# Turning the row maxima in one instruction, and the reciprocal of the softmax sums on another engine

**Profiler page.** The page is one execution under the profiler, slowest core; times in us unless marked ns, Lnnn a source line. Parts: engine busy times, 40 slices in busy tenths (PEclk is TensorE's granted clock), DMA queues, the critical chain, the costliest instruction groups (busy, mean ns, idle before and its releaser), DMA issues.

```text
span 914.2 us, 21120 instructions
## 1 busy us (share of the span) xinstructions
PE 864.4 (95%) x7068; PEld 375.2 (41%) x7068; DVE 788.4 (86%) x1092; ACT 652.3 (71%) x1251; POOL 153.9 (17%) x529
## 2 busy tenths in 40 slices
PE   6999988999999989999999999999999999999997
PEld 4666654333333323333333333333333333333655
DVE  3777789999999979999999999999999999941765
ACT  3555521788888858888888878888888888887442
POOL 6243311011111101111111111111111111111220
PEclk9999985999999989999999999999999999999999
DMA  3224320000000000000000100000000000000011
GB/s 102 75 65 133 95 96 24 20 29 28 27 25 27 26 27 25 26 26 25 25 24 25 32 30 31 28 25 24 24 24 24 26 25 27 3 2 1 24 35 35
DMA packets 25185, 31.84 MB, mean 35 GB/s; under 512 B 2864, under 2 KB 17968, under 8 KB 25136
## 3 DMA queue, kind: packets, MB, share of 16 engines
q1 hardware_dynamic: 24448, 30.58, 10.7%
q10 hardware_dynamic: 688, 0.59, 0.3%
HBM read 21.73 MB, written 8.39 MB: 33 GB/s over the span
## 4 chain that ended last, share of the span: by engine, by line
PE 85%; DVE 9%; issue 4%; ACT 1%; DMA 0%; POOL 0%; DVEq 0%; ACTq 0%
PE bank L954 33%; PE bank L967 29%; DVE m_neg L738 5%; PE wide L859 5%; PE bank L870 5%; PE wide L860 4%; PE wide L919 4%; DVE o_s L761 2%; PE bank L884 1%; PE bank L895 1%; PE bank L885 1%; PE bank L887 1%; PE bank L848 1%; PE bank L877 1%; DMA x_n<-x 0%
## 5 line engine op out<-in xcount | busy, mean ns | idle before, releaser
L592 ACT ACTIVATE probs<-bank 128x512 f32<-128x512 f32 x1024 | 556.1, 595 | 151.8 <-PE bank L954 96.6
L738 DVE TENSOR_REDUCE m_neg<-wide 128x1 f32<-128x1024 f32 x512 | 606.5, 1208 | 30.7 <-PE wide L919 29.8
L954 PE MATMUL bank<-q_op,k_op 64*128 64x512 f32 x1024 | 389.0, 453 | 4.3 <-issue 4.3
L919 PE MATMUL wide<-k_op,q_op 60*128 60x512 f32 x1024 | 384.3, 459 | 5.0 <-DVE m_neg L738 4.8
L967 PE MATMUL bank<-probs,v 128*32 128x256 f32 x4096 | 329.2, 393 | 25.0 <-DVE o_s L761 25.0
L954 PEld LDWEIGHTS bank<-q_op,k_op 64*128 64x128 f32 x1024 | 157.2, 187 | 222.9 <-ACT probs L592 200.1
L967 PEld LDWEIGHTS bank<-probs,v 128*32 128x32 f32 x4096 | 81.8, 108 | 210.3 <-ACT probs L592 156.3
L919 PEld LDWEIGHTS wide<-k_op,q_op 60*128 60x128 f32 x1024 | 156.1, 190 | 21.9 <-DVE m_neg L738 19.2
L655 DVE SCALAR_TENSOR_TENSOR gated<-th,wide 128x512 f32<-128x512 f32 x48 | 32.6, 679 | 48.1 <-ACT th L540 47.8
L440 POOL COPY v<-v_all 128x72 f32 (+1 forms) x32 | 8.0, 251 | 316.5 <-PE bank L967 316.5
L540 ACT ACTIVATE th<-wide 128x512 f32<-128x512 f32 x48 | 28.5, 595 | 45.8 <-PE wide L860 45.7
(11 more groups left out here) (84 smaller groups left out, 407.8 us busy)
## 6 DMA issues: line engine op xcount, KB each, us to landing
q_op<-q_spill SPq DMA_DIRECT2D x64, 128.0 KB
k_op<-k_spill SPq DMA_DIRECT2D x128, 64.0 KB
q_spill<-q_p SPq DMA_DIRECT2D x8, 512.0 KB, 3.6
x_n<-x SPq DMA_DIRECT2D x8, 256.0 KB, 2.9
x_r<-x SPq DMA_DIRECT2D x8, 256.0 KB, 3.3
k_spill<-k_p SPq DMA_DIRECT2D x8, 256.0 KB, 4.2
out<-out_c SPq DMA_DIRECT2D x8, 256.0 KB, 2.3
q_op<-m_rows SPq DMA_DIRECT2D x64, 16.0 KB
```

Source lines behind the costliest of these rows:

```text
L592: act.activation(probs[:, i % 2, g, 4 * half:4 * half + 4, :].rearrange("p t s -> p (t s)"), t_b[(4 * i + q) % 3][:, :], ACT.Exp, scale=SM ...
L738: dve.tensor_reduce(m_neg[:, par, g, st:st + 1], wide[g][:, :], AX.X, ALU.max, negate=True).then_inc(a_used, 1)
L919: i = mm(wide[g][:, 512 * half:512 * half + 512], q_op[rows, slot, P * st:P * st + P], k_op[rows, slot, 512 * half:512 * half + 512], star ...
L954: mm(t_b[idx % 3][:, :], k_op[rows, u, P * i:P * i + P], q_op[rows, u, 512 * half:512 * half + 512], start=True, stop=True).then_inc(t_rea ...
```

**Starting point.**

- median of 3 runs: 918.17 us (912.25 to 925.78)
- the profiled execution: 916.06 us, span 914.2 us
- TensorE busy: 864.4 us (95%)
- VectorE busy: 788.4 us (86%)
- ScalarE busy: 652.3 us (71%)
- GpSimd busy: 153.9 us (17%)
- mean granted TensorE clock: 0.975 of full
- chain that ended last: PE 85%, DVE 9%, issue 4%, ACT 1%

**Reference program.**

```python
scores = jnp.einsum('bsnd,btnd->bnst', q4, k4) * scale
probs = jax.nn.softmax(scores, axis=-1)
a_dot = jnp.einsum('bnst,btnd->bsnd', probs, v4)
...
a_mem = (num / den).reshape(B, S, QH, D_HEAD)
...
out = (a_dot * (1.0 - w) + a_mem * w).reshape(B, S, D_MODEL)
```

**Patch.** The maxima's parts are turned by one instruction over 128 partitions in place of four over 32; its result lies in four blocks of partitions, so eight transfers per pair take the place of two (the first pair keeps the old form). The maxima run five tiles ahead in place of four; three tiles of pair 1 are done before the loop in place of four, and each of the loop's first two steps does two. The turn stands before tile 4's maxima in place of between the two of tile 5. The reciprocal of the sums goes from VectorE to GpSimd, as a power with exponent -1, and GpSimd splits the maxima before it adds the attention.

```diff
--- before.py
+++ after.py
@@ -37,7 +37,8 @@
 HALF = P // GROUP
 MAXROW = HALF - MPARTS
 SLOTS = 4
-LEAD = 4
+LEAD = 5
+START = 3
 LN_EPS = 1e-5
 FFN_SCALE = 1.0 / 127.0
 TANH_SCALE = 0.5 * FFN_SCALE
@@ -49,7 +50,8 @@
 MSTEPS = 6
 SQ = 32
 BLOCKS = P // SQ
-MLOADS = GROUP
+MLOADS = GROUP * BLOCKS
+MFIRST = GROUP
 
 
 def build(nc, x, wq, wk, wv, memory, memory_norm, memory_weight, wg_t, wu_t, wd_t, out):
@@ -118,11 +120,11 @@
         m_hi, m_mid = sb("m_hi", [P, GROUP, TILES], bf16), sb("m_mid", [P, GROUP, TILES], bf16)
         m_res = sb("m_res", [P, GROUP, TILES])
         m_parts = sb("m_parts", [P, GROUP, MPARTS, TILES])
-        m_rows = sb("m_rows", [SQ, GROUP, P])
+        m_rows, m_first = sb("m_rows", [P, GROUP, SQ]), sb("m_first", [SQ, GROUP, P])
         probs = sb("probs", [P, 2, GROUP, TILES, P])
         v9 = sb("v9", [P, 2, TILES, VPAD])
         o_s = sb("o_s", [P, 2, GROUP, TILES, SQ])
-        r_sum = sb("r_sum", [P, 2, GROUP, TILES])
+        r_sum, neg_16 = sb("r_sum", [P, GROUP, TILES]), sb("neg_16", [P, GROUP, TILES])
         r_mix = sb("r_mix", [P, GROUP, TILES])
         omw_16 = sb("omw_16", [P, GROUP, TILES])
         o_n = sb("o_n", [P, GROUP, TILES, DH])
@@ -161,8 +163,8 @@
         a_ready, a_used, m_split, m_turned, m_in = (
             sem(n) for n in ("a_ready", "a_used", "m_split", "m_turned", "m_in"))
         t_ready, p_ready, pv_done = (sem(n) for n in ("t_ready", "p_ready", "pv_done"))
-        v9_ready, o_sb, o_rec, o_norm, xm_added = (
-            sem(n) for n in ("v9_ready", "o_sb", "o_rec", "o_norm", "xm_added"))
+        v9_ready, o_sb, o_norm, xm_added = (
+            sem(n) for n in ("v9_ready", "o_sb", "o_norm", "xm_added"))
         stored = [sem("stored0"), sem("stored1")]
         waits_passed = sem("waits_passed")
         CREDIT = 16
@@ -244,6 +246,12 @@
         def ahead(i):
 
             return (1, i + LEAD) if i + LEAD < TILES else (2, i + LEAD - TILES)
+
+        def tiles_ahead(first, u, i):
+
+            if first and u == 0 and i < LEAD - START:
+                return [(1, START + 2 * i), (1, START + 2 * i + 1)]
+            return [ahead(i)]
 
 
         @block.sync
@@ -323,7 +331,12 @@
                 sp.wait_ge(m_turned, at(1, K, 1))
                 for g in range(GROUP):
                     rows = q_op[HALF * g + MAXROW:HALF * g + MAXROW + MPARTS, slot, :].bitcast(f32)
-                    sp.dma_start(rows.rearrange("a (t s) -> a t s", t=TILES), m_rows[:, g, :]).then_inc(m_in, 16)
+                    if isinstance(K, int) and K == 0:
+                        sp.dma_start(rows.rearrange("a (t s) -> a t s", t=TILES), m_first[:, g, :]).then_inc(m_in, 16)
+                    else:
+                        rows = rows.rearrange("a (t b i) -> a t b i", b=BLOCKS, i=SQ)
+                        for b in range(BLOCKS):
+                            sp.dma_start(rows[:, :, b, :], m_rows[SQ * b:SQ * b + SQ, g, :]).then_inc(m_in, 16)
 
             m_to_operand(0, 0)
             for h in range(2):
@@ -366,6 +379,7 @@
                 pool.sem_inc(spilled[h], CREDIT)
             pool.memset(neg_half[:, :], -0.5)
             pool.memset(neg_one[:, :], -1.0)
+            pool.memset(neg_16[:, :, :], -1.0)
             pool.memset(mem_s[:, :], 0.0)
             pool.memset(norm_s[:, :], 0.0).then_inc(zeroed, 1)
             pool.memset(ident[:, :], 0.0)
@@ -444,13 +458,15 @@
 
             def add_attention(J, par):
 
-                wait_alone(pool, o_rec, at(1, J, 1))
-                pool.tensor_tensor(r_mix[:, :, :], r_sum[:, par, :, :], omw_16[:, :, :], ALU.mult).then_inc(o_norm, 1)
-                wait_alone(pool, o_norm, at(2, J, 1))
+                wait_alone(pool, o_sb, at(1, J, 1))
+                pool.tensor_tensor(r_sum[:, :, :], o_s[:, par, :, :, DH], neg_16[:, :, :], ALU.pow).then_inc(o_norm, 1)
+                wait_alone(pool, o_norm, at(3, J, 1))
+                pool.tensor_tensor(r_mix[:, :, :], r_sum[:, :, :], omw_16[:, :, :], ALU.mult).then_inc(o_norm, 1)
+                wait_alone(pool, o_norm, at(3, J, 2))
                 pool.tensor_tensor(o_n[:, :, :, :], o_s[:, par, :, :, 0:DH],
                                    r_mix[:, :, :].unsqueeze(3).broadcast_to([P, GROUP, TILES, DH]), ALU.mult
                                    ).then_inc(o_norm, 1)
-                wait_alone(pool, o_norm, at(2, J, 2))
+                wait_alone(pool, o_norm, at(3, J, 3))
                 for g in range(GROUP):
                     dst = xm[:, bass.ds(J, 1), :, DH * g:DH * g + DH].rearrange("p a t d -> p (a t) d")
                     i = pool.tensor_tensor(dst, dst, o_n[:, g, :, :], ALU.add)
@@ -469,10 +485,10 @@
                         values(J + 1, (u + 1) % 2)
                     if last and u == SLOTS - 1:
                         gather_x2(1, 0)
+                    if not (last and u == SLOTS - 1):
+                        split_max(J + 1, (u + 1) % 2)
                     if not (first and u == 0):
                         add_attention(J - 1, (u - 1) % 2)
-                    if not (last and u == SLOTS - 1):
-                        split_max(J + 1, (u + 1) % 2)
 
                     if last and u in AHEAD_CHUNK:
                         ffn_scale(f3, *AHEAD_CHUNK[u])
@@ -746,12 +762,15 @@
             def turn_max(K):
 
                 dve.wait_ge(m_split, at(MSTEPS, K, MSTEPS))
-                if not (isinstance(K, int) and K == 0):
-                    dve.wait_ge(m_in, at(16 * MLOADS, K, 0))
-                for b in range(BLOCKS):
-                    i = dve.transpose(m_rows[:, :, SQ * b:SQ * b + SQ],
-                                      m_parts[SQ * b:SQ * b + SQ, :, :, :].rearrange("p g a t -> p g (a t)"))
-                i.then_inc(m_turned, 1)
+                if isinstance(K, int) and K == 0:
+                    for b in range(BLOCKS):
+                        i = dve.transpose(m_first[:, :, SQ * b:SQ * b + SQ],
+                                          m_parts[SQ * b:SQ * b + SQ, :, :, :].rearrange("p g a t -> p g (a t)"))
+                    i.then_inc(m_turned, 1)
+                    return
+                dve.wait_ge(m_in, at(16 * MLOADS, K, 16 * (MFIRST - MLOADS)))
+                dve.transpose(m_rows[:, :, :].rearrange("p g i -> p (g i)"),
+                              m_parts[:, :, :, :].rearrange("p g a t -> p (g a t)")).then_inc(m_turned, 1)
 
             def turn_sums(J, par):
 
@@ -776,10 +795,6 @@
                 do(proj_residues, pair, h, -1)
                 do(proj_moments, pair, h, 0)
 
-            def reciprocals(J, par):
-                dve.wait_ge(o_sb, at(1, J, 1))
-                dve.reciprocal(r_sum[:, par, :, :], o_s[:, par, :, :, DH]).then_inc(o_rec, 1)
-
 
             chunk_loop(dve, phase1)
             before, last = (CHUNKS // 2 - 1, 0), (CHUNKS // 2 - 1, 1)
@@ -793,7 +808,7 @@
             first_maxima(8, 10)
             memory_read(*last)
             first_maxima(10, 2 * TILES)
-            for st in range(LEAD):
+            for st in range(START):
                 row_maxima(1, 1, st)
                 if st == 0:
                     turn_max(0)
@@ -802,18 +817,18 @@
                 for u in range(SLOTS):
                     J = it * SLOTS + u
                     for i in range(TILES):
-                        n, st = ahead(i)
+                        n, st = tiles_ahead(first, u, i)[0]
                         maxima = not without_maxima(last, u, i)
                         if i == 1 and not (first and u == 0):
                             turn_sums(J - 1, (u - 1) % 2)
+                        if i == 4 and not (last and u == SLOTS - 1):
+                            turn_max(J + 1)
                         if maxima:
                             row_maxima(J + n, (u + n) % 2, st, [0])
-                        if i == 2 and not (first and u == 0):
-                            reciprocals(J - 1, (u - 1) % 2)
-                        if i == 5 and not (last and u == SLOTS - 1):
-                            turn_max(J + 1)
                         if maxima:
                             row_maxima(J + n, (u + n) % 2, st, [1])
+                        for n, st in tiles_ahead(first, u, i)[1:]:
+                            row_maxima(J + n, (u + n) % 2, st)
 
                         if last and u in AHEAD_CHUNK:
                             ahead_moments(i, *AHEAD_CHUNK[u])
@@ -826,7 +841,6 @@
                 ffn_hidden(f3, pair, h, 1)
                 if isinstance(pair, int) and 2 * pair + h == 0:
                     turn_sums(PAIRS - 1, 1)
-                    reciprocals(PAIRS - 1, 1)
                 if not (isinstance(pair, int) and 2 * pair + h == 0):
                     do(lambda *c: ffn_moments(f3, *c), pair, h, 2)
                 ffn_hidden(f3, pair, h, 2)
@@ -946,7 +960,7 @@
 
                 idx = 4 * i + q
                 if idx == 0:
-                    pe.wait_ge(m_in, at(16 * MLOADS, J, 16 * MLOADS))
```

(8 more changed lines are left out.)

**Estimate beforehand.** TensorE, busy 96% of the attention loop, was taken to set the end, with VectorE stopping it in two places. Pair gains of 6 to 12 us against 2.4 us at the start gave net about 8 us: 910 us, range 897 to 927.

**Outcome.** Slower: a run takes 0.59% more time than it did.

| | before | after |
|---|---|---|
| median of 20 runs | 916.31 us (909.34 to 932.50) | 919.94 us (917.41 to 923.00) |
| profiled execution, span | 916.06 us, 914.2 us | 920.26 us, 918.1 us |
| VectorE busy, instructions | 788.4 us, 1092 | 776.3 us, 967 |
| GpSimd busy | 153.9 us | 246.3 us |
| instruction packets (queue q8) | 33, 0.54 MB | 69, 1.13 MB |

The ratio is 1.0059, 95% interval 1.0036 to 1.0083: 0.6% slower, where 0.9% faster was forecast. The ratios in this document leave out those runs of the kernel before that lie more than 1.5% above its fastest, as it scatters much more than the changed kernel; with all 20 runs the medians differ by 0.4%.

The account below looks back on a forecast made before the run.

Parts of the forecast that it names:

- the 2% that were held most likely: Whole kernel: time within 2% of the kernel before, chance 0.77; faster by over 2% 0.12, slower 0.11.
- A pair gains 0.2 to 0.4 us: Attention loop: TensorE's waits for row maxima, the lag of four turns, go; 6 to 12 us in all.
- the 29 us of VectorE's work: Attention loop: three turns and the reciprocal leave VectorE, 0.95 us a pair over 31 pairs; most not on the path.
- the stop for the turn of the sums: Attention loop: TensorE's larger wait, 19.7 us for 23 pairs, follows its own products and one 1.2 us maximum; it stays.
- The reciprocal of the softmax sums is off the path: Attention loop: 0.253 us leaves VectorE; the power costs GpSimd perhaps 4 us, but it idles most of the pair.
- A tile of maxima more at the start, 2.4 us: Loop start: one tile fewer before the loop, two more inside its first steps, costing about 2.4 us.
- The strongest way to slower, late transfers: After the maxima's turn: eight issues take 5.5 us; pieces landing 1 us late cost each pair about 0.9 us, 938 us.
- Net about 8 us, and 910 us: Whole kernel: pair gains of 6 to 12 us against 2.4 us of maxima at the start give 910 us.

**Why the prediction was wrong.**

The forecast was 910 us, a gain of 8; the measured time is 919.94 us against 916.31, 0.6% slower. The time lies in the range that was given, 897 to 927 us, and the difference within the 2% that were held most likely, but the direction is wrong.

**The main cause of the measured outcome is TensorE's jump back at the end of its loop of four pairs, to code that has to be fetched again.** The loop goes over 32 pairs of attention heads. In the changed kernel the code is no longer at hand at any of the five jumps: TensorE stops for 2.8 us on the average (13.9 us in five waits), and behind the stop that was looked at closely the granted clock is 0.50 for 5 us. About nine packets of code are fetched on each turn of the loop; the kernel before, in its profile, fetches nine behind the first jump and then none over the next four, which cost nothing. In the profiled executions the jumps cost 18.8 us after and 6.2 us before, 12.6 us more, which is more than all that the change gains. With TensorE's loop written out, and nothing else altered, the changed kernel took 902.05 us where it took 918.65 with the loop on the same chip; the kernel before, written out in the same way, took 911.30 us. Without jumps the change is thus 9.25 us, 1.0%, faster, close to the 8 us that were forecast for it. With the jumps the sign is not firm: on that chip the median of all 19 runs of the kernel before was 921.65 us, above the 918.65 of the changed one.

**A pair gains 0.2 to 0.4 us because the row maxima are turned by one instruction in place of four: right.** Pairs fell from 21.17 to 20.80 us, 11.7 us over the loop where 6 to 12 were said. With the four turns and two transfers put back, at the new place ahead of tile 4's maxima, the pairs took 21.30 us against 20.80, so it is the single turn that gains. The prediction was also right not to count the 29 us of VectorE's work that the change takes away: the stop for the turn of the sums remained (15.1 us in 19 waits, 19.7 in 23 before). VectorE's busy time fell by 12.1 us only, from 788.4 to 776.3, mostly because the row maxima themselves took 621.1 us in place of 606.5; why they did stays open.

**The reciprocal of the softmax sums is off the path, and GpSimd has the time to make it as a power: right.** The power takes 2.92 us (about 4 were estimated), and GpSimd is busy for 27% of the span. With the reciprocal put back on VectorE the kernel took 926.75 us against 927.54 with the power on GpSimd (both with three warm-up multiplications fewer at the start), and pairs of 20.80 us in both.

**A tile of maxima more at the start, 2.4 us: right, within the scatter.** The first turn of the sums comes 3.4 us later in the two profiles, and 3.0 us later in the two kernels without jumps, which ran on one chip; but a second profile of the changed kernel has it 1.4 us earlier than the first (182.65 against 184.04 us).

**The strongest way to slower, late transfers: not what happened.** The eight small transfers take 5.4 us to issue, as reckoned (5.5), but no pair waits for them: without TensorE's jump, and with the transfers as they are, TensorE's matmuls have no wait at the start of a pair. The stops come without the eight transfers too: the kernel before with three warm-up multiplications more and two transfers a pair had five of them, 17.0 us.

**The step that failed is "Net about 8 us, and 910 us".** It added up what the change does to a pair and to the start (6 to 12 us less 2.4, so 3.6 to 9.6 by its own terms; that 8 came so near to the 9.25 us without jumps is in part luck, as the pairs gained the most that was allowed them), and took the rest of the execution as fixed. The rest held a cost that belongs to no instruction of the diff, the jumps of the loop, and it was put at nothing without a reason: it grew by 12.6 us, from 6.2 to 18.8. There were signs of it: the profile of before has one stop of 4.3 us that nothing in it explains ("issue", once), and its runs lie 13 us apart at three runs. Both fit code that only just stays in place. The Trainium skill, page "Runtime: NRT & Kernel Launch", section "Instruction fetch mechanics", says that instructions come in blocks of 16 KiB, that TensorE's store holds 128 KiB, and that a taken branch to a block outside the current window of two blocks waits for its fetch. The trace agrees on the blocks (30 packets, 0.49 MB) and on the wait at the jump (2.80 us). On the window of two the traces differ: written out, the four pairs of a turn take about six packets (22 from 430 to 730 us), yet as a loop the kernel before fetched none in that stretch, so that all of its loop had stayed in place.

What stays open is why the loop of before mostly stays in place and that of the changed kernel never did in the profiles. With 12 instructions more ahead of the loop the kernel before had five stops and 933.97 us, without any part of the change; but on that chip it ran from 909.4 to 939.1 us with nothing moved, so it is not shown that the 12 instructions did it. With 12 fewer ahead of the loop the changed kernel kept its five stops (927.54 us on the same chip). Whether the place or the length of the code decides, or something that differs from run to run, was not found.

**What to carry to other kernels.**

Where a loop's body is long, look at the instruction packets and at the "issue" waits by turn of the loop before and after a change: a kernel can stop at every jump back after a small edit, here at 2.8 to 4.2 us a jump, and that hides a real gain. When a gain that the trace shows per step does not arrive in the total, list the steps one by one; the odd ones, here every fourth pair, point to the cause. To measure a small change cleanly, write the critical engine's loop out in both versions: the scatter of the kernel before fell from 30 us to 3 here, and the change showed as the 1.0% that it is.

**What the runs showed of the hardware.**

A stop of 2.8 us made a pair 4.2 us longer; the granted clock of TensorE, at 1.00 before it, is at 0.50 from 502.4 to 507.5 us behind it. With TensorE's loop written out the kernel fetches 54 packets of code (0.88 MB) and stops for none of them in the loop, while with the loop the changed kernel fetches 69 and stops at each of five jumps: what costs is the fetch at a jump, not the fetching. A loop that takes about six packets written out can stay in place from turn to turn: the kernel before fetched none from 404 to 756 us. A turn over 128 partitions by 64 columns takes VectorE as long as one over 32 partitions by 64, 0.234 against 0.231 us.
